# Attention scores from bfloat16 parts in 64-row blocks, with entry 0 laid out by TensorE and a lead of 8 slots

### What is the reference?

```python
def attention(target, source, mask):                 # per entry
    q, k, v = (W @ input + b for each of Wq, Wk, Wv)  # 16 heads of 8
    dot = einsum('bhdt,bhds->bhts', q, k) / sqrt(8)
    m = mask[:, :, :, None] * mask[:, :, None, :]
    dot = m * dot - (1.0 - m) * 1000000.0
    return einsum('bhts,bhds->bhdt', softmax(dot, axis=-1) * m, v)

x = x + tanh(g_xattn) * attention(layernorm(x), ctx, mask)
h = silu(bitlinear(layernorm(x), W1))                # rounded activations, ternary weights
x = x + tanh(g_ffn) * bitlinear(h, W2)
```

### Which lines change?

Scores are computed from bfloat16 operands. Each masked value of q and k is split into three bfloat16 parts (a rounded value, the rounded rest, and what is left), and a head gets a block of 64 rows: six products of parts by 8 channels, two rows for the mask's constant in two bfloat16 parts, three for the shift in three parts and three more rows. For entry 0, TensorE lays out the blocks by matmuls with selecting matrices, and ScalarE and VectorE copy them to SBUF; for entry 1 and the later pairs, SP transfers do it, 24 and 4 a pair. The lead of the maxima goes from 13 slots to 8. The shift of an entry goes in two halves: GpSimd splits it in three parts, TensorE transposes it in bfloat16, and ScalarE issues the transfers. The up stage goes through the `ps_max` banks in two halves, the feed-forward stages are placed up to 13 slots later, the clip of the weights moves from VectorE to GpSimd, and the biases are loaded as rows and transposed by TensorE. Attention with v, the gather and the projections stay fp32.

```diff
-    AHEAD = 13
+    AHEAD = 8
+SEGMENTS = ((0, 0), (0, 1), (1, 0), (1, 1), (2, 0), (0, 2))
+PARTS = 3
+HALF = 64
-        ENTRY_EVENTS = {"shift": 9 - AHEAD, "att": 10, "back": 11,
-                        "y": 12, "y_max": 13, "y_quant": 13, "y_turn": 14, "up": 15, "h": 16, "h_quant": 16, "h_turn": 18,
-                        "down": 20}
+        PE_ENTRY = {"shift0": 5 - AHEAD, "shift1": 9 - AHEAD, "att": 10, "back": 12, "y_turn": 18, "up0": 19, "up1": 21,
+                    "h_turn": 28, "down": 32}
+        DVE_ENTRY = {"att": 11, "back": 13, "y_max": 16, "silu0": 20, "silu1": 22, "h_max0": 23, "h_max1": 24, "down": 33}
+        POOL_ENTRY = {"nm0": 4 - AHEAD, "nm1": 8 - AHEAD, "y": 13, "y_quant": 16, "h_quant": 24}
+        W_AT = {"w_total": -3, "w_round1": 0, "w_round2": 1, "w_clip": 3, "w_turn1": 9, "w_turn2": 11}
-        q4 = sb("q4", [128, PAIRS, QH, 2 * T], F32)
-        k4 = sb("k4", [128, PAIRS, QH, 2 * T], F32)
+        rows = sb("rows", [128, 2, U, 2, 2 * T], BF16)
+        def at_rows(o, b, h):
+            i = h % 2
+            return rows[HALF * i:HALF * (i + 1), b // 2 % 2, h // 2, o, (b % 2) * T:(b % 2 + 1) * T]
...
+            def qk_to_rows(p, n):                       # SP
+                o, g = 1 - n // len(SEGMENTS), n % len(SEGMENTS)
+                if g == 0:
+                    sp.wait_ge(S["qk_low"], 2 * p + 2 - o)
+                cols = pair_cols(p)
+                for i in range(2):
+                    sp.dma_start(rows[HALF * i + HD * g:HALF * i + HD * (g + 1), p % 2, :, o, cols],
+                                 parts[HALF * i:HALF * (i + 1), o, SEGMENTS[g][o], cols]).then_inc(qk_rows[p], 16)
...
+            def split_shift(b, half):                   # GpSimd
+                pool.wait_ge(S["vec_out"], vec_end[("max", 2 * (U * b + UQ * (half + 1)) - 1)] + 1)
...
+                link(nc.gpsimd.tensor_copy(to[0], src4))
+                link(nc.gpsimd.tensor_tensor(rest4, src4, to[0], ALU.subtract))
+                link(nc.gpsimd.tensor_copy(to[1], rest4))
+                nc.gpsimd.tensor_tensor(to[2], rest4, to[1], ALU.subtract).then_inc(S["nm_ready"], 1)
...
+                    if what in ("shift0", "shift1"):    # ScalarE
...
+                        nc.scalar.activation(negm[:, half, :], ps_exp[0:NM, n % 2, 0:T // 2].bitcast(BF16),
+                                             ACT.Copy).then_inc(S["mix_out"], 1)
...
+                            act.dma_start(dst, negm[j * NM // 2:(j + 1) * NM // 2, half, :]).then_inc(S["shift_in"], 16)
...
+            def copy_block(u):                          # TensorE, entry 0
...
+                for o in (0, 1):
+                    to = bank[:, o * T:(o + 1) * T]
+                    for k in range(PARTS):
+                        nc.tensor.matmul(to, copies[:, o, k, u, :], parts[:, o, k, 0:T], start=(k == 0), stop=False)
+                    ins = nc.tensor.matmul(to, aug_sel[:], aug[:, o, 0:T], start=False, stop=True)
+                ins.then_inc(S["copied"], 1)
...
-                ins = nc.tensor.matmul(bank[:, c * T:(c + 1) * T], at_rows(q4, b, h)[:, c * 128:(c + 1) * 128],
-                                       at_rows(k4, b, h), start=True, stop=True)
+                ins = nc.tensor.matmul(bank[:, c * T:(c + 1) * T], at_rows(0, b, h)[:, c * 128:(c + 1) * 128],
+                                       at_rows(1, b, h), start=True, stop=True)
```

More of the change, by code:

```diff
@@ L142, in gated_block @@
[L142 to L149, removed]
@@ new lines, in gated_block, with of_entry @@
+        PE_PAIR = {"k": -10, "q": -9}
+        DVE_PAIR = {"stats": -14}
+        ACT_PAIR = {"k": -10, "q": -9, "hi_k": -9, "hi_q": -8, "mid_k": -8, "mid_q": -7}
+        POOL_PAIR = {"xn": -14, "mask_k": -10, "mask_q": -9, "rest_k": -9, "rest_q": -8, "low_k": -8, "low_q": -7}
+        V_PE, V_DVE = -7, -6
+        W_AT = {"w_total": -3, "w_round1": 0, "w_round2": 1, "w_clip": 3, "w_turn1": 9, "w_turn2": 11}
+        LAST = U * (B - 1) + 34
+        def of_entry(table, s):
+            return [(w, b) for b in range(B) for w, at in table.items() if s == U * b + at]
@@ new lines, in of_pair, with of_weights, of_v, pe_events @@
+        def of_pair(table, s):
+            return [(w, p) for p in range(1, PAIRS) for w, at in table.items() if s == max(2 * U * p - AHEAD + at, 1 - AHEAD)]
+        def of_weights(s):
+            return [(w, 0) for w, at in W_AT.items() if s == at]
+        def of_v(at, first, s):
+            return [("v", p) for p in range(PAIRS) if s == (2 * U * p + at if p else first)]
+        def pe_events(s):
+            return of_weights(s) + of_pair(PE_PAIR, s) + of_v(V_PE, -1, s) + of_entry(PE_ENTRY, s)
@@ L194, in _ @@
+            sp.dma_start(x_sb[:, 2:4, :], x[2:4].rearrange("b c t -> c b t")).then_inc(S["ld_x2"], 16)
             load_mask(2, B, S["ld_mask_rest"])
             sp.dma_start(x_sb[:, 4:B, :], x[4:B].rearrange("b c t -> c b t")).then_inc(S["ld_x_rest"], 16)
[L196 to L234, removed]
+            def aug_to_rows(p):
+                if p >= 2:
+                    sp.wait_ge(S["exp_full"], exp_at[("exp", 2 * U * (p - 1) - 1)] + 1)
+                sp.wait_ge(S["aug_set"], 2)
+                cols = pair_cols(p)
+                for o in range(2):
+                    for i in range(2):
+                        src = aug[:, o, p * 2 * T + cols.start:(p + 1) * 2 * T].unsqueeze(1)
+                        dst = rows[HALF * i + MASK_ROW:HALF * (i + 1), p % 2, :, o, cols]
+                        sp.dma_start(dst, src.to_broadcast([AUG, U, cols.stop - cols.start])).then_inc(aug_rows[p], 16)
@@ new lines, in _ @@
+            for n in range(2 * len(SEGMENTS)):
+                qk_to_rows(0, n)
+            for s in range(-AHEAD, LAST):
+                for p in range(1, PAIRS):
+                    at = s - (2 * U * p - AHEAD - 8)
+                    if at == 0:
+                        aug_to_rows(p)
+                    if 1 <= at <= 6:
+                        qk_to_rows(p, 2 * at - 2)
+                        qk_to_rows(p, 2 * at - 1)
+                for what, b in of_entry(DVE_ENTRY, s):
+                    if what == "down":
+                        sp.wait_ge(S["vec_out"], vec_end[("down", b)] + 1)
+                        sp.dma_start(out[b], x_sb[:, b, :]).then_inc(S["stored"], 16)
@@ new lines, in _ @@
+            for g, by in enumerate(SEGMENTS):
+                for o in (1, 0):
+                    dst = copies[:, o, by[o], :, :].rearrange("p u (i r) -> p i u r", i=2)[:, :, :, HD * g:HD * (g + 1)]
+                    nc.gpsimd.tensor_copy(dst, identb[:].rearrange("p (i d u) -> p i u d", i=2, d=HD)).then_inc(S["copies_set"], 1)
+            pool.wait_ge(S["ld_mrow"], 16)
+            pool.wait_ge(S["dve_consts"], 1)
+            first = slice(0, T)
+            rest = slice(T, B * T)
+            nc.gpsimd.tensor_scalar(aug[:, 1, first], mrow[:, first], aug_by[:, 0:1], aug_by[:, 1:2], ALU.mult, ALU.add)
@@ new lines, in _ @@
+            nc.gpsimd.tensor_scalar(aug[:, 0, first], mrow[:, first], aug_by[:, 2:3], 0.0, ALU.mult, ALU.add).then_inc(S["aug_set0"], 1)
+            pool.wait_ge(S["ln_stats"], 2)
+            link(inverse_std(mv[:, 1:2, 1], rstd[:, 1:2], minus_half[:, 0:1]))
+            link(nc.gpsimd.tensor_scalar(minus_mean[:, 1:2], mv[:, 1:2, 0], -1.0, 0.0, ALU.mult, ALU.add))
+            nc.gpsimd.tensor_scalar(xn[:, T:2 * T], x_sb[:, 1, :], minus_mean[:, 1:2], rstd[:, 1:2],
+                                    ALU.add, ALU.mult).then_inc(S["xn_ready"], 1)
@@ new lines, in _, with mask_qk @@
+            nc.gpsimd.tensor_scalar(aug[:, 1, rest], mrow[:, rest], aug_by[:, 0:1], aug_by[:, 1:2],
+                                    ALU.mult, ALU.add).then_inc(S["aug_set"], 1)
+            nc.gpsimd.tensor_scalar(aug[:, 0, rest], mrow[:, rest], aug_by[:, 2:3], 0.0, ALU.mult, ALU.add).then_inc(S["aug_set"], 1)
+            def mask_qk(o, p):
+                m = 2 * p + 1 - o
+                cols = pair_cols(p)
+                pool.wait_ge(S["qk_evac"], m + 1)
+                if p == 1:
+                    pool.wait_ge(S["ld_mask_rest"], 16)
+                nc.gpsimd.tensor_tensor(qk[:, o, cols], qk[:, o, cols],
+                                        mask_b[:, 2 * p + cols.start // T:2 * p + 2, :].rearrange("p b t -> p (b t)"),
+                                        ALU.mult).then_inc(S["qk_masked"], 1)
@@ L397, in _ @@
-            act.dma_start(bv_b[:], bv.rearrange("(o c) -> o c", o=1).to_broadcast([128, 128])).then_inc(S["ld_bias2"], 16)
+            act.dma_start(c_sb[:, 0, :], ctx_in[0]).then_inc(ld_c[0], 16)
+            for o, bvec in ((0, bq), (1, bk)):
+                act.dma_start(bias_r[o:o + 1, :], bvec.rearrange("(o c) -> o c", o=1)).then_inc(S["ld_bias"], 16)
+            act.dma_start(x_sb[:, 1, :], x[1]).then_inc(S["ld_x1"], 16)
+            act.dma_start(c_sb[:, 1, :], ctx_in[1]).then_inc(ld_c[1], 16)
@@ new lines, in first_part, with block_copy @@
+            def first_part(o, k):
```

(175 more changed lines are left out.)

605 lines of the change are left out of this document (305 added, 300 removed).

### What does the profiler show before the change?

The page is one execution under the profiler, slowest core; times in us unless marked ns, Lnnn a source line. Parts: engine busy times, 40 slices in busy tenths (PEclk is TensorE's granted clock), DMA queues, the critical chain, the costliest instruction groups (busy, mean ns, idle before and its releaser), DMA issues.

```text
span 278.8 us, 4807 instructions
## 1 busy us (share of the span) xinstructions
PE 207.9 (75%) x1900; PEld 116.0 (42%) x1908; DVE 138.3 (50%) x255; ACT 113.8 (41%) x136; POOL 99.7 (36%) x154
## 2 busy tenths in 40 slices
PE   0397789677878977785798879879869989945304
PEld 0144464344455543543354436445535535515102
DVE  3223553345457575776737577666766322232130
ACT  0133002551574546444454635536454566531011
POOL 4029992600004522556263232223413403512530
PEclk9998555555799999999989979988997999995555
DMA  4990000200000050010005000000000020000000
GB/s 132 320 344 1 0 15 24 54 16 0 2 2 5 21 59 2 0 18 1 2 19 61 1 2 0 5 0 2 6 0 2 23 76 0 21 0 0 19 0 19
DMA packets 7744, 8.89 MB, mean 32 GB/s; under 512 B 1544, under 2 KB 6296, under 8 KB 7720
## 3 DMA queue, kind: packets, MB, share of 16 engines
q1 hardware_dynamic: 4828, 5.91, 8.5%
q10 hardware_dynamic: 2896, 2.69, 2.8%
HBM read 5.65 MB, written 1.05 MB: 24 GB/s over the span
## 4 chain that ended last, share of the span: by engine, by line
PE 61%; DVE 17%; ACT 6%; POOL 6%; issue 5%; DMA 3%; ACTq 1%; POOLq 0%; DVEq 0%
PE ps_exp L797 23%; PE ps_max L788 10%; DVE nmx L601 8%; PE ps_pv L815 7%; DVE hb L646 3%; PE ps_max L826 3%; PE ps_max L873 3%; PE ps_exp L857 3%; DMA bias<-in_L_xattn_bq 3%; ACT probs L459 2%; PE ps_exp L865 2%; PE ps_max L702 2%; PE ps_exp L700 2%; PE ps_exp L720 2%; PE ps_exp L698 1%
## 5 line engine op out<-in xcount | busy, mean ns | idle before, releaser
L601 DVE TENSOR_REDUCE nmx<-ps_max 128x2 f32<-128x512 f32 x128 | 82.5, 687 | 70.8 <-PE ps_max L788 70.3
L459 ACT ACTIVATE probs<-ps_exp 128x1024 f32<-128x1024 f32 x64 | 65.6, 1025 | 74.3 <-PE ps_exp L797 74.3
L797 PE MATMUL ps_exp<-q,k 32*128 32x256 f32 x512 | 78.8, 427 | 21.3 <-DVE hb L646 10.6
L788 PE MATMUL ps_max<-k,q 32*128 32x256 f32 x512 | 89.1, 473 | 6.3 <-DVE nmx L601 6.3
L797 PEld LDWEIGHTS ps_exp<-q,k 32*128 32x128 f32 x512 | 48.5, 199 | 45.3 <-issue 24.9
L788 PEld LDWEIGHTS ps_max<-k,q 32*128 32x128 f32 x512 | 53.4, 222 | 16.5 <-DVE nmx L601 9.9
L815 PE MATMUL ps_pv<-probs,v_aug 128*32 128x256 f32 x512 | 43.0, 410 | 0.0
L259 POOL TENSOR_SCALAR rstd<-mv 128x1 f32<-128x1 f32 (+1 forms) x12 | 2.7, 229 | 71.1 <-DVE mv L520 37.1
L815 PEld LDWEIGHTS ps_pv<-probs,v_aug 128*32 128x32 f32 x512 | 10.4, 110 | 22.4 <-issue 21.8
L646 DVE SCALAR_TENSOR_TENSOR hb<-hb,ps_exp 128x1024 f32<-128x1024 f32 x8 | 9.7, 1215 | 18.7 <-ACT hb L497 18.7
L353 POOL TENSOR_SCALAR hs<-hs,ys 128x1 f32<-128x1 f32 x8 | 2.4, 300 | 45.9 <-DVE hs L649 45.9
(11 more groups left out here) (119 smaller groups left out, 237.4 us busy)
## 6 DMA issues: line engine op xcount, KB each, us to landing
w_nat<-in_L_ffn_W ACTq DMA_DIRECT2D x2, 1024.0 KB, 10.4
out<-x_sb SPq DMA_DIRECT2D x8, 128.0 KB, 1.8
mask_b<-in_mask_Bx1x_fk SPq DMA_DIRECT2D x1, 768.0 KB, 7.4
k<-qk SPq DMA_DIRECT2D x12, 64.0 KB
q<-qk SPq DMA_DIRECT2D x12, 64.0 KB
c_sb<-in_ctx ACTq DMA_DIRECT2D x2, 256.0 KB, 6.3
x_sb<-in_x SPq DMA_DIRECT2D x2, 256.0 KB, 4.5
x_sb<-in_x SPq DMA_DIRECT2D x1, 512.0 KB, 8.4
```

What stands on the lines that cost most here:

```text
L459: nc.scalar.activation(probs[:, s % PROBS, :], ps_exp[:, exp_at[("exp", s)] % 2, :], ACT.Exp).then_inc(S["exp_done"], 1)
L601: nc.vector.tensor_reduce(nmx[:, b % 2, :, h % 4 * QH + h // 4], ps_max[:, at % VEC, :].rearrange("t (c s) -> t c s", c=2), AX_X, ALU.max, ...
L788: ins = nc.tensor.matmul(bank[:, c * T:(c + 1) * T], at_rows(q4, b, h)[:, c * 128:(c + 1) * 128], at_rows(k4, b, h), start=True, stop=True)
L797: ins = nc.tensor.matmul(bank[:, o:o + T], at_rows(k4, b, h)[:, c * 128:(c + 1) * 128], at_rows(q4, b, h), start=True, stop=True)
```

### How long did it take before?

| | before |
|---|---|
| time, median of 3 runs | 280.47 us (278.37 to 281.14) |
| profiled execution, its span | 278.8 us |
| mean granted TensorE clock | 0.841 |
| busy PE / PE weight loads | 207.9 / 116.0 us |
| busy VectorE / ScalarE / GpSimd | 138.3 / 113.8 / 99.7 us |
| chain that ended last | PE 61%, DVE 17%, ACT 6%, POOL 6% |

### Did it help?

Slower: a run takes 12.9% more time than it did.

The kernel after takes 315.77 us (median of four runs, 314.43 to 317.58) where the kernel before takes 279.94 on the same chip: a ratio of 1.1285, 95% interval 1.1207 to 1.1362, or 36 us more.

A forecast was written before the change was run, and what follows sets the result against it. VectorE was to set the pace, with ScalarE and GpSimd near it, at 2.35 us a slot. Start 45, slots 150 and end 33 make 228, plus 4 for weight rounding: 232 us, range 210 to 256.

The forecast's parts named there:

- 2.35 us a slot: Slots between start and end: three engines near each other with three banks between, taken as 2.35 us, 150 for 64.
- TensorE at 1.8 us: Each slot: scores fall from 2.2 to about 0.55 us, so TensorE needs about 1.8 with the other stages.
- VectorE, ScalarE and GpSimd all near 2: Each slot: VectorE 1.37 us of reductions plus about 0.8 of entry stages; ScalarE about 1.9; GpSimd close to 1.9.
- a quarter: Score matmuls: if one bfloat16 pass costs a quarter of the fp32 time, a slot's scores take about 0.55 us.
- to price GpSimd's splits by their length: GpSimd each slot: q and k split subtractions about 1.27 us; with the splits of the shifts, close to 1.9.
- The start: Before the slots: first maxima near 23 us, exponentials at about 45 instead of 64.66, with a lead of 8 slots.
- the waits for biases: Start: splits and copies through TensorE stand where these waits stood, so first maxima come about when they did, near 23 us.
- 22 were forecast: Start: from first maxima near 23 us to exponentials at about 45, at VectorE's pace with the weights' sums.
- The 4 us for rounding the weights on ScalarE: Added to the 228 us sum: 4 us for weight rounding on ScalarE, giving 232.
- The end: Behind the last gather: about 33 us instead of 25, as later feed-forward stages leave more of entry 6 there.
- The way to slower that was named: Slots: lower TensorE clock doubles fp32 work, GpSimd's splits delay the next pair; 3.2 us a slot, about 287; slower 0.05.

### Why the prediction of a faster kernel was wrong

**The main cause.** The new kernel takes 315.8 us instead of 279.9 because the way of a shift from the maxima to the exponentials grew longer while the lead that hides it shrank. Its first new link, the split in three bfloat16 parts, is on GpSimd, which takes its work in order, and there the split stood behind the rounding of h and y of earlier entries. TensorE, in order as well, stood 28.7 us before the transposes of the splits. With GpSimd's order changed alone, the splits and y ahead of h, that wait fell to 4.6 us and the kernel took 288.1 us: 27.7 of the 36 us by the medians (its four runs lay between 282.6 and 290.4). In the kernel before, the shifts did not pass GpSimd, and no instruction stood waiting for their transfer.

The Trainium skill ("PSUM — Partial Sum Buffer", section "Engine vs sequencer instructions") says: "ScalarE/VectorE/GpSimdE queues are strict FIFO." The trace agrees: GpSimd idled 5.01 us for a maximum of h, and for the last 2.5 us of them the maxima of the split behind it were already there.

**The second cause: transfers.** The 64-row blocks of a pair of entries need 24 transfers of 64 KB and four of 128 KB where the old blocks needed eight of 64 KB and three for fixed rows. A shift transfer that must land among them took 5.19 us in one pair and 6.13 in the next, and TensorE waited 12.5 us for shifts in all. With GpSimd's order mended and the transfers of entries 4 to 7 left out, the kernel took 271.2 us instead of 288.1 (282.6 in the fastest run there), so all late transfers together cost 11 to 17 us. That is below the kernel before, which did have such transfers, eleven a pair: what the added ones alone cost, and whether it covers the 8 us of the loss that the order leaves, was not measured. Which part is the shifts' landing, and which is the wait for q and k themselves, was not separated either.

The Trainium skill ("DMA: Bandwidth & Descriptors", section "Issuing engines are not separate DMA queues") says that transfers started by different engines run on the same 16 DMA engines and interleave. The trace fits it: the late shifts came from ScalarE's queue, the crowd from SP's. The page adds that several issuers only save the time of issuing, which it calls usually small next to the transfer itself. Here it counts: the 24 issues of entry 1 hold SP from 38.5 to 54.5 us, and with the shifts put back on SP, behind such issues, the kernel took 5 to 7 us more.

**The step that failed: 2.35 us a slot.** The prediction added each engine's work for a slot, found TensorE at 1.8 us and VectorE, ScalarE and GpSimd all near 2, and allowed a little for their meeting. In its own terms, the forecast of 45 us to the first exponential scores, 150 for 64 slots up to the last gather and 33 for the end became 55.2, 229.0 and 29.0: nearly all of the error is in the slots. From exponential to exponential a slot took 3.51 us, more than the 2.82 before. No engine's work fills that time. The stretch of the exponentials, before and then after (us; busy us and instructions of PE, PE loads, DVE, ACT, POOL; clock; DMA share; GB/s):

```profile
66.70:244.50 177.80, 148.90 (x1676) 83.80 (x1682) 104.67 (x182) 92.80 (x112) 59.30 (x96) 0.94 0.07 13
56.80:277.70 220.90, 144.15 (x1238) 61.86 (x1236) 105.83 (x200) 101.86 (x139) 77.49 (x174) 0.75 0.20 32
```

One busy time was mis-sized, that of TensorE: about 2.25 us a slot instead of 1.8, hardly less than the 2.33 before, at a granted clock of 0.75 instead of 0.94. The four bfloat16 score matmuls of a group take 0.39 us at the higher clock and 0.61 at the lower, where the eight fp32 records took 1.11 and 2.10: about a third, where the prediction took a quarter. But 2.25 is still below the 2.35 that was forecast. The larger error was to price GpSimd's splits by their length, some 1 us for four small operations, and not by their place: what counts is when the engine gets to them. GpSimd is busy for only 38% of the whole span and still ended the longest wait of TensorE.

Beyond the order and the transfers something is left: with both taken away the kernel is still 39 us above the forecast, and a slot of its profiled execution took 2.99 us. One candidate is the up stage, which now goes through VectorE's banks: TensorE stood 6.6 and 5.2 us before it, for two operations of VectorE. Another is the clip of the weights, 1.89 us for each half on GpSimd where VectorE took 0.69, which lies on the chain from 67.6 to 71.5 us. No run took these apart.

**The start: predicted at 45 us to the first exponential scores, measured 55.2** (the first exponential itself at 56.8). The gain over the 64.7 before was right in sign. The first maxima came at 30.4 us instead of 22.9. TensorE stood 10.7 us, until 16.9, for the transposed biases, which ScalarE copies only behind all its load issues, and then laid out four of the eight blocks of entry 0, from 22.0 to 29.2. The prediction priced the waits for biases as gone. From the first maxima to the first exponential scores it took 25 us where 22 were forecast. The first exponential then stood about 1.1 us more on ScalarE, behind a cast that waited for the 24 transfers that SP issues one after another from 38.5 to 54.5 us. No run took this part by itself. The 4 us for rounding the weights on ScalarE had the right length, two records of 1.99 us.

**The end: predicted at 33 us behind the last gather, measured 29** (313.3 − 284.3). Close, and off the main path of the error.

**The way to slower that was named** had the lower clock for its cause, and GpSimd's splits holding up the next pair, at 287 us. GpSimd was the right engine, but the splits that stopped TensorE were those of the shifts. The clock did fall, from 0.841 to 0.735, more as a consequence than a cause as far as the runs show: with 28 extra matmuls ahead of five of the stops it rose to 0.792, and the kernel took 310.4 us, 5.4 less; with the order mended and no extra work it was 0.798, and there the fastest of four runs had the lowest clock, 0.767. No run brought the clock back to the 0.841 of before with the order as it was, so its full price stays open.

**ScalarE as the issuer of the shifts** had no term in the sum. It spends 0.72 us on each of 32 issues, 23 us that no busy time shows. With the shifts moved back to SP, the order mended and the late transfers left out, the kernel took 278.2 us instead of 271.2: in that kernel the move is a gain, and nothing shows it as a part of the loss.

### What carries over to other kernels?

The busy time of the busiest engine in a stage is a lower bound on that stage, not a forecast of it (2.25 us a slot here, against 3.51): for each new link on the way between two engines, ask what stands ahead of it in its engine's order, and when that in turn becomes ready. Where a lead is shortened, count the links that it must hide, with the landing of a transfer among the other transfers of that moment. An engine that is idle and waiting for the wrong thing shows in the trace as a long idle time ended by one producer, while the data of the instruction behind is long there; changing the order of that engine is a cheap test.

### What did the runs show of the hardware?

The prediction had not expected that the same normalisation of 128x256 values on GpSimd costs less than half in the kernel after, where the mean is negated first and added instead of subtracted. The group of the kernel before:

```profile
L332 POOL TENSOR_SCALAR y<-x_sb,mv,rstd 128x256 f32<-128x256 f32 x8 | 9.9, 1243 | 0.9
```

and of the kernel after:

```profile
L422 POOL TENSOR_SCALAR y<-x_sb,minus_mean,rstd 128x256 f32<-128x256 f32 x8 | 4.4, 549 | 0.9
```

1,243 against 549 ns, for one more small operation of 0.19 us that negates the mean. The other normalisation on GpSimd, that of `xn`, shows the same: 1,233 against 553 ns. No run changed this line alone; besides the operation, only the tile that holds the mean differs.
